# Selector matmuls on two 32-row strips of one half of the array, a projection matmul on the other half

### What is the reference?

```python
# banded attention, H = 16 heads, D = 64, W = 256: query i attends keys |i-j| <= W
q = split_heads((h @ Wq.T + bq) / sqrt(D)); k = split_heads(h @ Wk.T + bk); v = split_heads(h @ Wv.T + bv)
probs = softmax(where(valid, q k^T, -inf));  ctx = probs @ v
x = x + layernorm(attention(layernorm(x)))
x = x + layernorm(relu(layernorm(x) @ W1 + b1) @ W2 + b2)     # 1024 -> 4096 -> 1024
```

### What was edited?

The eight selector matmuls of a T step become a step of their own. All eight of a pair lie in one half of the array: head 0 on its first 32 rows, head 1 on its second 32. The halves alternate with the slot. After the first two, the first projection piece that the slot has for the other half is issued, then the other six. The planner of the lanes charges 1.03 for the eight in the lane that has them. `sel` and the operand `mh` hold their rows in four groups of 32 instead of two of 64.

```diff
+def sel_lane(s):
+    return s % 2
+SEL_COST = 1.03
...
+    for j in range(5):
+        s = 5 * n + 1 + j
+        if 0 <= s < 5 * NU:
+            (low_extra, high_extra)[sel_lane(s)].setdefault(j * pairs // 5, []).insert(0, (SEL_COST, None))
...
         u, p = divmod(s, 5)
+        among = where.get(s, [])
         if 0 <= u < NU:
+            beside = [item for item in among if item[0] == ("h", "l")[sel_lane(s)]][:1]
+            among = [item for item in among if item not in beside]
+            order.append(("sel", u, p, 0))
+            order += beside
+            order += [("sel", u, p, qi) for qi in range(1, 4)]
             order.append(("T", u, p))
-        order += where.get(s, [])
+        order += among
...
+            elif kind == "sel":
+                u, p, qi = it[1], it[2], it[3]
+                if qi == 0:
+                    if u == 0:
+                        hold(s_late, 16 * 3)
+                    hold(s_mc, u + 1)
+                for hd in range(2):
+                    strip = 64 * sel_lane(5 * u + p) + 32 * hd
+                    rows = slice(strip, strip + 32)
+                    mm = pe.matmul(ps_T[:, 512 * hd + 128 * qi:512 * hd + 128 * qi + 128],
+                                   sel[rows, 128 * qi:128 * qi + 128], mT[u % 2][rows, :],
+                                   start=(qi == 0), stop=False, tile_position=(strip, 0))
+                    if qi == 0 and hd == 0 and pair_no(u, p) > 1:
+                        mm._wait_ge(s_ex, pair_no(u, p) - 1)
             elif kind == "T":
-                for qi in range(4):
-                    for hd in range(2):
-                        rows = slice(64 * hd, 64 * hd + 64)
-                        mm = pe.matmul(ps_T[:, 512 * hd + 128 * qi:512 * hd + 128 * qi + 128],
-                                       sel[rows, 128 * qi:128 * qi + 128], mT[u % 2][rows, :],
-                                       start=(qi == 0), stop=False)
-                        if qi == 0 and hd == 0 and pair_no(u, p) > 1:
-                            mm._wait_ge(s_ex, pair_no(u, p) - 1)
...
-                view = mh[u % 2][:].rearrange("p (h q c) -> p q h c", h=2, c=2)
-                g.tensor_copy(view[:, 0:4, :, 0], both)._wait_ge(s_neg, u + 1).then_inc(s_mh, 1)
-                g.tensor_tensor(view[:, 0:4, :, 1], both, view[:, 0:4, :, 0], op=ALU.subtract)._wait_ge(
+                view = mh[u % 2][:].rearrange("p (l h q c) -> p l q h c", l=2, h=2, c=2)
+                twice = both.unsqueeze(1).to_broadcast([128, 2, 4, 2])
+                g.tensor_copy(view[:, :, 0:4, :, 0], twice)._wait_ge(s_neg, u + 1).then_inc(s_mh, 1)
+                g.tensor_tensor(view[:, :, 0:4, :, 1], twice, view[:, :, 0:4, :, 0], op=ALU.subtract)._wait_ge(
...
-    sel = np.zeros((2, 64, 512), np.float32)
+    sel = np.zeros((4, 32, 512), np.float32)
```

More of the change, by code:

```diff
@@ L720, in tensor_program @@
                 g, j = divmod(u, 8)
-                if u == 0:
-                    hold(s_late, 16 * 3)
-                hold(s_mc, u + 1)
-                for qi in range(4):
-                    for hd in range(2):
-                        rows = slice(64 * hd, 64 * hd + 64)
-                        mm = pe.matmul(ps_T[:, 512 * hd + 128 * qi:512 * hd + 128 * qi + 128],
-                                       sel[rows, 128 * qi:128 * qi + 128], mT[u % 2][rows, :],
-                                       start=(qi == 0), stop=False)
-                        if qi == 0 and hd == 0 and pair_no(u, p) > 1:
-                            mm._wait_ge(s_ex, pair_no(u, p) - 1)
                 tiles = [t for t in PAIR_TILES[p] if 4 * g + t >= FIRST]
```

### Where does the old version spend its time?

The page is one execution under the profiler, slowest core; times in us unless marked ns, Lnnn a source line. Parts: engine busy times, 40 slices in busy tenths (PEclk is TensorE's granted clock), DMA queues, the critical chain, the costliest instruction groups (busy, mean ns, idle before and its releaser), DMA issues.

```text
span 1581.2 us, 39883 instructions; the slowest of 8 cores (1574.6 to 1581.2 us)
## 1 busy us (share of the span) xinstructions
PE 1545.1 (98%) x17496; PEld 929.9 (59%) x17496; DVE 929.2 (59%) x1567; ACT 678.3 (43%) x985; POOL 375.8 (24%) x538
## 2 busy tenths in 40 slices
PE   5999999999999999999999999999999999999998
PEld 3676877877778788864444444444444444444443
DVE  3677999999999887754543353353452443442323
ACT  4566677777778766662222132131231230221211
POOL 2243566666666555550000000000000000000000
PEclk8999999999999999999999999999999999999999
DMA  9633468676766712257454234143234242332002
GB/s 199 137 98 80 97 127 149 129 143 142 136 132 126 163 36 83 83 188 234 166 147 120 81 107 119 68 133 107 92 110 118 94 131 69 120 93 80 27 19 75
DMA packets 134076, 180.11 MB, mean 114 GB/s; under 512 B 69776, under 2 KB 102800, under 8 KB 130576
## 3 DMA queue, kind: packets, MB, share of 16 engines
q1 hardware_dynamic: 128688, 150.29, 33.4%
q0 software_dynamic: 5216, 27.27, 10.5%
HBM read 134.54 MB, written 67.11 MB: 128 GB/s over the span
## 4 chain that ended last, share of the span: by engine, by line
PE 93%; ACT 3%; DMA 1%; DVE 1%; issue 1%; SPq 1%; POOL 0%; ACTq 0%; POOLq 0%
PE ps L826 26%; PE ps L854 26%; PE ps L808 19%; PE ps L777 7%; PE ps L727 4%; PE ps L739 4%; PE ps L691 4%; ACT pT_sb L1063 1%; PE ps L844 1%; DMA xe_sb<-x 1%; DMA wq_sb<-wq 0%; ACT kT_sb L1084 0%; PE ps L795 0%; DVE neg_sb L929 0%; ACT xn_sb L1052 0%
## 5 line engine op out<-in xcount | busy, mean ns | idle before, releaser
L826 PE MATMUL ps<-x2T_sb,w_sb 128*128 128x512 bf16 x1920 | 415.7, 379 | 0.7 <-DMA x2T_sb<-xn_sb 0.7
L1063 ACT ACTIVATE pT_sb<-ps 128x1024 bf16<-128x1024 f32 x320 | 327.4, 1023 | 187.5 <-PE ps L739 180.2
L1152 POOL TENSOR_TENSOR pT_sb<-pT_sb,masks_sb 128x512 bf16<-128x512 bf16 (+1 forms) x320 | 308.3, 964 | 250.9 <-ACT pT_sb L1063 250.9
L929 DVE TENSOR_REDUCE neg_sb<-ps 128x2 f32<-128x1024 f32 (+2 forms) x256 | 306.4, 1197 | 67.2 <-PE ps L691 65.0
L826 PEld LDWEIGHTS ps<-x2T_sb,w_sb 128*128 128x128 bf16 x1920 | 187.7, 98 | 227.2 <-issue 1.1
L808 PE MATMUL ps<-xnT_sb,wk_sb 64*128 64x512 bf16 (+1 forms) x1104 | 282.4, 370 | 0.3 <-ACT qT_sb L1089 0.2
L808 PE MATMUL ps<-wv_sb,xnT_sb 64*128 64x512 bf16 x1088 | 280.6, 376 | 0.8 <-ACT qT_sb L1089 0.4
L808 PE MATMUL ps<-xnT_sb,wq_sb 64*128 64x512 bf16 (+1 forms) x1104 | 273.3, 356 | 0.0
L854 PE MATMUL ps<-w2a_sb,hb_sb 128*128 128x512 bf16 x992 | 219.2, 379 | 0.0
L777 PE MATMUL ps<-v_sb,pT_sb 64*128 64x65 bf16 x4944 | 201.8, 190 | 1.0 <-issue 0.5
L777 PEld LDWEIGHTS ps<-v_sb,pT_sb 64*128 64x128 bf16 x4944 | 184.0, 94 | 30.2 <-issue 11.8
(11 more groups left out here) (100 smaller groups left out, 1632.3 us busy)
## 6 DMA issues: line engine op xcount, KB each, us to landing
x_sb<-x SPq DMA_DIRECT2D x62, 512.0 KB, 4.4
ctx<-cx_sb SPq DMA_DIRECT2D x64, 256.0 KB, 3.6
xo_sb<-x SPq DMA_DIRECT2D x32, 512.0 KB, 3.9
o<-f_sb SPq DMA_DIRECT2D x31, 512.0 KB, 2.9
cl_sb<-ctx SPq DMA_DIRECT2D x28, 512.0 KB, 4.0
x<-x_sb SPq DMA_DIRECT2D x28, 512.0 KB, 4.9
w1b<-w POOLq DMA_DIRECT2D x32, 256.0 KB, 4.6
w2b<-w POOLq DMA_DIRECT2D x32, 256.0 KB, 5.0
```

The lines of the kernel that those rows point to most:

```text
L826: mm = pe.matmul(ps_h[n % 4], w1[:, ci * 1024 + e8 * 128:ci * 1024 + e8 * 128 + 128], x2T[:, e8 * 512:e8 * 512 + 512], start=(e8 == 0), st ...
L929: v.reduce_max(nb[:, 2 * p:2 * p + 2], ps_S.rearrange("p (h k) -> p h k", h=2)[:, :, 0:n], axis=AX, negate=True)._wait_ge(s_S, pair_no(u, ...
L1063: a.activation(pT[u % 2][:, 1024 * p:1024 * p + 1024], ps_T, ACT.Exp)._wait_ge(s_T, pair_no(u, p)).then_inc(s_ex, 1)
L1152: g.tensor_tensor(part, part, mask, op=ALU.mult)._wait_ge(s_ex, pair_no(u, p)).then_inc(s_mk, 1)
```

### What were the times without the change?

| | |
|---|---|
| times of 3 runs | 1587.08, 1878.38, 1885.17 us (median 1878.38) |
| profiled execution: its own time, its span | 1582.57 us, 1581.2 us |
| spans of the 8 cores | 1574.6 to 1581.2 us |
| mean granted TensorE clock | 0.994 to 0.999 |
| busy share of the span: TensorE, VectorE, ScalarE, GpSimd | 98%, 59%, 43%, 24% |
| chain that ended last, by engine | TensorE 93%, ScalarE 3%, DMA 1%, VectorE 1% |
| selector matmuls (L727) in that chain | 4% |

### What happened to the run time?

Run time went up by 12.1%.

The changed kernel takes 1779.70 us (median of three runs, 1778.90 to 1779.83), against 1587.08 and 1588.96 us for the kernel before: 1.121 times as long, 95% interval 1.1194 to 1.1225. The profiled execution took 1779.7 us at a granted clock of 0.995 to 0.999 (0.994 to 0.999 before).

What follows compares the result with a forecast made beforehand. TensorE was taken to bound attention, with VectorE close behind from 200 to 500 us. Gains of 11 us there and 15 us in the other pairs, together 26 us off 1582.6, gave 1557 us, range 1540 to 1615.

Steps and rivals of the forecast that it cites:

- TensorE sets the pace in attention, on both 64-row halves: Attention: TensorE is 99.75% busy from 200 to 300 us, 98.11% from 600 to 700; each half holds its own queue.
- Eight selectors on two 32-row strips of one half take 0.22 us: Selector matmuls of a pair: the eight, four column-blocks deep, take 0.22 us as before, now on one half.
- Meanwhile the other half does a projection matmul: During the selectors, the other half does needed projection work, freeing 0.11 us a pair, 35 us at most.
- The way to the slower side that the prediction named: At strip-height changes: TensorE empties four times a pair, 205 us less the gain, about 1760 us; chance almost a third.
- The chances: Whole kernel: faster by over 2% 0.25, within 2% 0.45, slower by over 2% 0.30.
- nothing before mixed strip heights: Profile rows of the kernel before: none mixes strip sizes, so the slower way got almost a third.
- VectorE will hold the gain back to 26 us: From 200 to 500 us VectorE needs 1.88 us a pair, leaving 11 us gain; other 169 pairs keep 15 us.

### Why was the prediction wrong?

The prediction was 1557 us, range 1540 to 1615, a gain of 26 us over the profiled 1582.6; measured were 1779.7 us, a loss of 12%. The main cause: TensorE does not run 32-row and 64-row matmuls beside each other. At each switch from one height to the other it finishes what is streaming and spends about 0.10 us more, and the new kernel has four such switches in each of 320 pairs. In the new order, with each head's selectors in a half of their own, the kernel took 1625.3 us with them on 64 rows and 1779.9 with them on 32.

- **TensorE sets the pace in attention, on both 64-row halves: right.** The loss appears one for one in the span: the last selector starts 197 us later and the span is 197 us longer.
- **Eight selectors on two 32-row strips of one half take 0.22 us: right by itself.** Three pairs on one half pass in 0.16 us. With the strips moved one into each half the time was the same (1779.92 us).
- **Meanwhile the other half does a projection matmul: this step failed.** It was carried over from a row in which 65-column products ran beside a 512-column projection. Both have 64 rows; the row said nothing of two heights. In the changed kernel the projection starts 0.16 us after the selector pair though it uses other rows, and the next selectors 0.32 us after it. The two kernels just named, 1625.3 and 1779.9 us, differ in this height alone: 155 us from one number. The Trainium skill says so ("TensorEngine Tiling (Array Packing)", section Key Properties): changing the tiling mode, not just the tile, drains TensorE. The traces agree: nothing overlapped across such a change, and 0.31 us passed after a 512-column matmul that streams in 0.21. They show that 32 rows by 128 columns and 64 rows by 128 are two modes in this sense.
- **The way to the slower side that the prediction named (32-row and 64-row matmuls not running beside each other, four changes a pair at 0.16 us, about 1760 us): the mechanism was right, and the figure came near by luck.** A change costs about 0.10 us and not the whole 0.16 by which a 128-column matmul is drawn longer than it streams: four make 0.40 to 0.42 us a pair, 128 to 136 us instead of 205. A gain of 26 us was taken off that never came. Left out was that the projection then stands alone in the array: 0.21 us on both halves, half of it lost, 34 us. Together that is 162 to 170 of the 192 us. Of the rest some 15 belong to the new order: with two changes a pair in both, the kernel took 1671.7 us in the new order, the projection behind step T, and 1656.6 in the old. The remainder may be halves that reach a change at different times, which no run isolates.
- **The chances.** Slower had 0.30, and the range, up to 1615, left that way out altogether. The prediction held that nothing before mixed strip heights. Its rows did not, but the trace that they come from did, at three places where its attention ends: from 64-row matmuls of 512 columns to 128-row ones 0.31 us passed twice, instead of 0.21, and from a 128-row one of 65 columns back to 64 rows 0.125, where 65 columns stream in about 0.03. That gave the price, 0.10 us a change, and by it an estimate of 320 x (0.40 + 0.11) = 163 us of loss, 0.40 for four changes and 0.11 for the projection alone in the array. What it could not tell is whether strips that share no rows pay it too. With a mechanism that would act more than a thousand times and no row against it, the gain, small by any count, deserved less trust.
- **VectorE will hold the gain back to 26 us: not tested.** VectorE fell from 94.7 to 73.3% busy from 200 to 300 us, because it waited; the case in which it would bind never came up.

The count of changes settles the cause: neither the place of the strips nor the new order is in these runs. In the old order, with no change of height the kernel took 1585.5 us on one chip and 1587.3 on another; with two changes a pair 1656.6 on the first, with eight 1915.3 on the second. Per pair that is 0.22 and 1.03 us more, so 0.111 a change for two; for eight, 0.85 for the changes at 0.106 and about 0.18 for the heads that no longer stream beside each other. Taking the projection out from between the selectors, which leaves two changes of four, gave back 108 us.

A second, smaller cost lies in the order. With no height changed at all, the new order was 40 us slower than the old. About 30 of these stayed when the planner no longer charged the selectors to one half. How they arise is not shown. It may be that a 512-column projection ahead of a selector on its own half at times holds up the other half too: in one slot the other half sat 0.15 us beyond its own streaming until the projection had streamed. In another it did not, its selectors starting while the projection streamed. In the changed kernel this cost merges with the waits at the changes of height and is not to be added to them.

### What carries over to other kernels?

Keep every matmul of a tightly mixed stretch at one strip height. If some must be short, gather them: the cost goes by the number of changes (about 0.10 us each, and all overlap across them), not by the number of short matmuls. Before carrying "these two overlap" over from a row, see that the pair to come has the same shape in the array, not only disjoint rows. And where TensorE is 98% busy before and after, compare matmuls per window and the time from start to start; the busy share does not show lost overlap.

### What did the runs show of the hardware that was not expected?

- A change of strip height costs 0.09 to 0.11 us beyond the streaming, in either direction (64 to 32 rows: 0.095 after a 512-column matmul of step S and 0.106 after the projection; 32 to 64: 0.104 and, from the last selector to step T, 0.094), also between rows that do not touch. Changes between 64 and 128 rows in the kernel before cost 0.10 too (0.31 us after 512 columns).
- The two halves do not start their matmuls strictly in program order. With 64-row selectors in the new order, a matmul of step S started at 483.07, after a selector that stands behind it in the program (482.97).
- After a change the weight load starts together with its matmul, even where its rows are free; without a change the selectors' loads started 0.16 us ahead of the matmuls. The Trainium skill ("TensorE: Matmul & The Clock Gate", section The mechanism) says that a load overlaps running matmuls where the row groups differ; here, across two heights, the load for the other half did not (486.67, a pair of selectors having started at 486.51). Whether the 0.10 us is the array emptying or the weights arriving late was not separated.
- Two 32-row strips in one half stream together just as well as one in each half: 1779.70 and 1779.92 us.
